# Attention steps placed behind the gate and up products of an eight-core transformer block

### What is the reference?

```python
xn = layernorm(x)                                     # x: 4 x 2048 x 4096
q, k, v = heads(xn @ Wq), heads(xn @ Wk), heads(xn @ Wv)   # 32, 8, 8 heads of 128
q, k = rope(q), rope(k)
attn = softmax(causal(q @ k.T / sqrt(128)))
s = heads_joined(attn @ v) @ Wo
g = (xn @ w_gate.T) * s_gate                          # 11008 wide
u = (xn @ w_up.T) * s_up
f = ((silu(g) * u) @ w_down.T) * s_down
out = x + s * silu(f)
```

### What does the change do?

The attention stage is dissolved. After nearly each of the products of the gate and up jobs (all seven of a G job, five of a U job are open to it) TensorE does one step of scores or one group's transposes, and the weighted sum of two such places earlier. Scores have one pair of PSUM banks, the accumulators another, and bank_y and bank_z of the products are single banks now. SUMS has four slots of block sums instead of seven; K and V of one group of heads and two of the three exponential buffers lie in the rest. Gate's four Silus are done together behind the first copy of the up job, and their outputs stay in EA. The forms of the attention's result are made per two heads in a tail of RG, stored to a new HBM tensor (c_hbm), and loaded back into RG during the last segment of down, for output. Output's weight blocks are loaded in two parts. VectorE's order of sums and combinations is new in all stages.

```diff
-LAG = 4
+LAG = 2
+PERIOD = 63
+FIRST = 6
...
-        def bank_y(J):
-            return bank(2 + J % 2)
-
-        def bank_z(J):
-            return bank(4 + J % 2)
+        def bank_y():
+            return bank(2)
+
+        def bank_z():
+            return bank(3)
...
         def wsum(J, k):
-            s = (5 * J + k) % 7
-            return SUMS[:, s * 2048:s * 2048 + 128 * nchunk(J)]
+            o = (5 * J + k) % 4 * 2048
+            return SUMS[:, o:o + 128 * nchunk(J)]
...
+        PER_KV = len(STREAM) // KVH
+        HOSTS = [7 * i + k for i in range(2 * NP) for k in range(7) if i % 2 == 0 or k >= 2]
+        SC, TR = {}, {}
+        for kvh in range(KVH):
+            at = FIRST + PERIOD * kvh
+            for h in range(4 * kvh, 4 * kvh + 4):
+                for g in range(2):
+                    for jp in pairs(g):
+                        SC[pair_no(h, g, jp)] = HOSTS[at]
+                        at += 1
+                        if jp == 2 and (h % 4 or g):
+                            TR[2 * h + g - 1] = HOSTS[at]
+                            at += 1
+            TR[8 * kvh + 7] = HOSTS[at + 3]
+        S_AT = {v: n for n, v in SC.items()}
+        T_AT = {v: G for G, v in TR.items()}
+        PV_AT = {HOSTS[HOSTS.index(v) + LAG]: n for n, v in SC.items()}
...
+        KV0 = 4 * 2048
+        kbuf = SUMS[:, KV0:KV0 + 2048]
+        vbuf = SUMS[:, KV0 + 2048:KV0 + 2048 + 2080].rearrange("p (j c) -> p j c", c=130)
+
+        def acc(i):
+            return PS[:, 3072 + i * 256:3072 + i * 256 + 129]
+
+        accs = PS[:, 3072:4096].rearrange("p (i c) -> p i c", c=256)
+        ctr = PSb[:, 4096:4608].rearrange("p (i c) -> p i c", c=128)
...
-            return tail2(n % 7)
-
-        def ctx_blk(h, g):
-            k = {(0, 0): 6, (0, 1): 5, (1, 0): 1, (1, 1): 4}[h % 2, g]
-            return RG[:, k * REG + (h // 2) * 512:k * REG + (h // 2 + 1) * 512]
+            if n % 3 == 2:
+                return EAb[:, 4096:5120]
+            o = KV0 + 4128 + (n % 3) * 1024
+            return SUMS[:, o:o + 1024]
...
+        def head_form(k, c0, n):
+            if k == 6 and c0 >= 9:
+                return SUMS[:, KV0 + (c0 - 9) * 512:KV0 + (c0 - 9 + n) * 512]
+            if k == 5 and c0 >= 11:
+                return SUMS[:, KV0 + (c0 - 4) * 512:KV0 + (c0 - 4 + n) * 512]
+            u = (SEGP[-1] + SEGN[-1] + c0) % RING
+            return RG[:, k * REG + u * 512:k * REG + (u + n) * 512]
...
+            def raw_rest(J):
+                eng.wait_ge(p_out[J % 2], 16 * 8 * NSEG)
+                eng.dma_start(raw(J)[:, 6144:8192], wo[J - J_O, :, 6144:8192]).then_inc(raw_end[J % 2], 16)
+
+            def c_load(k, c0, n):
+                eng.dma_start(head_form(k, c0, n).rearrange("p (c j) -> p c j", j=512),
+                              c_hbm[c0:c0 + n, :, k * 512:(k + 1) * 512].rearrange("c p j -> p c j")).then_inc(h_in[k], 16)
+
             for J in range(J_D, J_O):
                 s, q = seg_of(J), (J - J_D) % 16
-                raw_load(J + 2)
+                if J == J_O - 1:
+                    for k in range(6):
+                        eng.wait_ge(S["pe_prod"], 7 * J + k + 1)
+                        c_load(k, 9, 2)
+                        if k < 5:
+                            c_load(k, 11, 5)
+                        if k == 2:
+                            raw_rest(J_O)
+                    raw_load(J_O + 1)
+                    raw_rest(J_O + 1)
+                else:
+                    raw_load(J + 2)
+                if s == NSEG - 1 and 1 <= q < 8:
+                    c_load(q - 1, 0, 9)
+                    if q == 6:
+                        c_load(5, 11, 5)
+                    elif q == 7:
+                        c_load(6, 9, 7)
...
+            def ctx_store(c):
+                eng.wait_ge(S["dv_cs"], 4 * (c + 1))
+                eng.dma_start(c_hbm[c, :, :].rearrange("p (k j) -> p k j", j=512),
+                              RG.rearrange("p (k r) -> p k r", r=REG)[:, :, 16 * KB + 512:16 * KB + 1024]
+                              ).then_inc(S["c_out"], 16)
...
+            for J in range(J_GU, J_D):
+                for k in range(7):
+                    at = slot(J, k)
+                    if k == 1 and kind(J) == "G" and J > J_GU:
+                        h_store((J - J_GU) // 2 - 1)
+                    G = G_AT.get(at - 1)
+                    if G is not None and G % 2 == 1:
+                        if G // 2 + 2 < NH:
+                            eng.wait_ge(S["pe_sc"], 12 * (G // 2 + 1))
+                            q_load(G // 2 + 2)
+                        if G % 8 == 7 and G // 8 + 1 < KVH:
+                            eng.wait_ge(S["pe_pv"], PER_KV * (G // 8 + 1))
+                            kv_load(G // 8 + 1)
+                    G = T_AT.get(at - 2)
+                    if G is not None and G % 4 == 3:
+                        ctx_store(G // 4)
+            h_store(NP - 1)
...
+                elif J == J_O:
+                    eng.wait_ge(h_in[k], 16 * (9 if k == 6 else 10))
+                base = SEGP[seg_of(J)] if kind(J) == "D" else 0
                 for c in range(nchunk(J)):
-                    u = (SEGP[seg_of(J)] + c) % RING if kind(J) == "D" else c
-                    if J == J_O and k == 0 and c == 15:
-                        eng.wait_ge(S["dv_cs"], 4 * 16)
-                    mm = eng.matmul(out, lhs[:, c * 128:(c + 1) * 128], opnd(k, u),
+                    rhs = head_form(k, c, 1) if kind(J) == "O" else opnd(k, (base + c) % RING)
+                    mm = eng.matmul(out, lhs[:, c * 128:(c + 1) * 128], rhs,
                                     start=(first and c == 0), stop=(c == nchunk(J) - 1),
                                     skip_group_check=True)
                 mm.then_inc(S["pe_prod"], 1)
+                if J_GU <= J < J_D:
+                    host(slot(J, k))
+
+            def scores(n):
+                h, g, jp = STREAM[n]
+                ql = skip(g, jp)
+                if n % 12 == 0:
+                    eng.wait_ge(q_in[h % 2], 16 * (h // 2 + 1))
+                if n % PER_KV == 0:
+                    eng.wait_ge(S["kv_in"], 32 * (h // 4 + 1))
+                if n >= 1:
+                    eng.wait_ge(S["ac_exp"], n)
+                if turns_before(SC[n]):
+                    eng.wait_ge(S["dv_ctx"], turns_before(SC[n]))
+                for m in range(2):
+                    ko = key_at(2 * jp + m)
+                    mm = eng.matmul(PS[:, (4 + m) * 512 + ql:(5 + m) * 512], kbuf[:, ko:ko + 128],
+                                    qbuf(h)[:, g * 512 + ql:(g + 1) * 512], start=True, stop=True)
+                mm.then_inc(S["pe_sc"], 1)
+
+            def weighted(n):
+                h, g, jp = STREAM[n]
+                G = 2 * h + g
+                ql = skip(g, jp)
+                if n == 0:
+                    eng.wait_ge(S["dv_one"], 1)
+                if masked(g, jp):
+                    eng.wait_ge(S["dv_mask"], masks_upto(h, g, jp))
+                else:
+                    eng.wait_ge(S["ac_exp"], n + 1)
+                if jp == 0 and G >= 1:
+                    eng.wait_ge(S["dv_nrm"], 2 * G)
+                for m in range(2):
+                    vo = jp + (0 if m else 8)
+                    for i in range(ql // 128, 4):
+                        mm = eng.matmul(acc(i), ptp(n)[:, m * 512 + i * 128:m * 512 + (i + 1) * 128],
+                                        vbuf[:, vo, 0:129],
+                                        start=(jp == 0 and m == 0 and i % 2 == 0),
+                                        stop=(m == 1 and i % 2 == 1 and jp == (i if g == 0 else 4 + i)))
+                mm.then_inc(S["pe_pv"], 1)
+
+            def turn(G):
+                eng.wait_ge(S["dv_nrm"], 2 * G + 2)
+                eng.wait_ge(S["ac_exp"], scores_before(TR[G]))
+                if G >= 1:
+                    eng.wait_ge(S["dv_ctx"], G)
+                for i in range(4):
+                    mm = eng.transpose(ctr[:, i, :], cq(G)[:, i * 128:(i + 1) * 128], iden_t[:])
+                mm.then_inc(S["pe_ctr"], 1)
+
+            def host(at):
+                if at in S_AT:
+                    scores(S_AT[at])
+                elif at in T_AT:
+                    turn(T_AT[at])
+                if at in PV_AT:
+                    weighted(PV_AT[at])
 
...
-                if J >= 2:
-                    eng.wait_ge(S["dv_c"], 3 * (J - 2) + 1)
-                product(J, 1, bank_y(J), wsum(J, 0), True)
+                if J >= 1:
+                    eng.wait_ge(S["dv_c"], 3 * (J - 1) + 1)
...
+            def silus(J):
+                p = (J - J_GU) // 2
+                if p == 0:
+                    eng.wait_ge(S["const_in"], 80)
+                for a, t in BLOCKS:
+                    wait_result(eng, J, a, t)
+                    eng.activation(gact(J, a, t), result(J, a, t), AF.Silu,
+                                   scale=sgT_t[:, 2 * p + a:2 * p + a + 1]).then_inc(S["ac_g"], 1)
+
```

(162 more changed lines are left out.)

341 lines of the change are left out of this document (111 added, 230 removed).

### Where does the old version spend its time?

One profiled execution on the slowest core, in us unless ns is written; L12 is line 12 of the kernel. 1 busy time (PEld: TensorE's weight loads), 2 busy tenths in 40 slices (PEclk: granted clock), 3 DMA queues, 4 the chain that ended last, 5 costly groups with the idle time before them and its releaser, 6 DMA issues.

```text
span 4809.8 us, 64618 instructions; the slowest of 8 cores (4771.3 to 4809.8 us)
## 1 busy us (share of the span) xinstructions
PE 4716.3 (98%) x23920; PEld 2228.4 (46%) x23920; DVE 2320.7 (48%) x3391; ACT 1057.0 (22%) x1608; POOL 168.4 (4%) x283
## 2 busy tenths in 40 slices
PE   7999999999999999999999999999999999899999
PEld 4444444444444444444444444444444444665444
DVE  5321677644444444444444443445555555555555
ACT  3200100111111111111111111331111134886000
POOL 0000000000000000000000000101001000000000
PEclk8899999999999999999999999999999999999999
DMA  8622355555555555555555555979888777212886
GB/s 143 126 55 41 77 109 109 108 103 111 102 110 102 110 103 110 102 110 102 109 102 110 102 110 121 218 160 222 190 208 208 189 176 164 59 43 54 194 200 173
DMA packets 185582, 606.55 MB, mean 126 GB/s; under 512 B 46880, under 2 KB 106016, under 8 KB 157888
## 3 DMA queue, kind: packets, MB, share of 16 engines
q0 software_dynamic: 43536, 410.67, 46.9%
q1 hardware_dynamic: 141744, 191.77, 12.2%
HBM read 858.63 MB, written 114.95 MB: 202 GB/s over the span
## 4 chain that ended last, share of the span: by engine, by line
PE 92%; ACT 3%; DMA 2%; issue 1%; DVE 1%; ACTq 0%; DVEq 0%; POOLq 0%; SPq 0%
PE PS L579 79%; PE PS L543 5%; PE PS L519 5%; ACT RG L795 3%; PE PS L643 2%; PE PS L664 1%; DMA SUMS<-x_tiles 1%; DMA RAW<-wd 1%; PE PS L509 1%; DVE bnst L811 0%; DMA MISC<-q_hbm 0%; DMA RG<-h_hbm 0%; PE PS L679 0%; DVE SUMS L866 0%; DVE SUMS L868 0%
## 5 line engine op out<-in xcount | busy, mean ns | idle before, releaser
L579 PE MATMUL PS<-RG,SUMS 128*128 128x512 bf16 x12880 | 2849.9, 379 | 12.1 <-ACT EA L748 9.6
L579 PEld LDWEIGHTS PS<-RG,SUMS 128*128 128x128 bf16 x12880 | 1259.9, 98 | 1537.7 <-issue 24.0
L579 PE MATMUL PS<-RG,RAW 128*128 128x512 bf16 x5152 | 1176.6, 379 | 0.4 <-DMA RG<-h_hbm 0.2
L860 DVE TENSOR_TENSOR SUMS<-RAW 128x2048 bf16<-128x2048 bf16 (+2 forms) x198 | 203.1, 1026 | 1312.1 <-DMA RAW<-wg 448.2
L579 PEld LDWEIGHTS PS<-RG,RAW 128*128 128x128 bf16 x5152 | 503.9, 98 | 608.5 <-issue 1.0
L748 ACT ACTIVATE EA<-PS 128x512 f32<-128x512 f32 x198 | 117.9, 595 | 1111.7 <-PE PS L579 1090.3
L754 ACT ACTIVATE EA<-PS 128x512 f32<-128x512 f32 x198 | 118.2, 597 | 994.9 <-PE PS L579 994.9
L795 ACT ACTIVATE RG<-PS 128x1024 bf16<-128x1024 f32 (+3 forms) x384 | 293.7, 809 | 52.0 <-PE PS L643 50.7
L959 DVE TENSOR_TENSOR EA<-EA,PS 128x512 f32<-128x512 f32 x198 | 135.5, 684 | 241.2 <-PE PS L579 241.1
L963 DVE TENSOR_TENSOR EA<-EA 128x512 f32<-128x512 f32 x198 | 136.4, 689 | 212.4 <-ACT EA L754 212.2
L519 PE MATMUL PS<-RAW,RG 128*128 128x512 bf16 x896 | 215.0, 404 | 3.6 <-DMA RAW<-wv 3.6
(11 more groups left out here) (88 smaller groups left out, 2005.2 us busy)
## 6 DMA issues: line engine op xcount, KB each, us to landing
RAW<-wg POOLq DMA_DIRECT2D x43, 2048.0 KB, 13.9
RAW<-wu POOLq DMA_DIRECT2D x43, 2048.0 KB, 14.5
RAW<-wd POOLq DMA_DIRECT2D x64, 1152.0 KB, 10.9
p_hbm<-RAW SPq DMA_DIRECT2D x80, 512.0 KB, 7.0
h_hbm<-RG SPq DMA_DIRECT2D x43, 896.0 KB, 7.8
RAW<-wq POOLq DMA_DIRECT2D x16, 2048.0 KB, 15.3
RAW<-p_hbm SPq DMA_DIRECT2D x64, 512.0 KB, 5.3
RAW<-wo POOLq DMA_DIRECT2D x16, 2048.0 KB, 17.0
```

What stands on the lines that cost most here:

```text
L579: mm = eng.matmul(out, lhs[:, c * 128:(c + 1) * 128], opnd(k, u), start=(first and c == 0), stop=(c == nchunk(J) - 1), skip_group_check=True)
L860: eng.tensor_add(dst, rblk(J, 1), rblk(J, 3)).then_inc(S["dv_ws"], 1)
```

### How long did it take before?

| | |
|---|---|
| median time | 4791.78 us |
| profiled execution | 4811.46 us, span of its slowest core 4809.8 us |
| spans of the eight cores | 4771.3 to 4809.8 us |
| TensorE busy | 4716.3 us (98%) |
| VectorE busy | 2320.7 us (48%) |
| ScalarE busy | 1057.0 us (22%) |
| chain that ended last | TensorE 92%, ScalarE 3%, DMA 2% |
| mean over the span, HBM | 202 GB/s |

### Did it help?

The kernel now needs 1.1% less time.

The changed kernel takes 4730.75 to 4741.98 us in three executions, against 4791.74 us and 4791.78 us before. The ratio is 0.9885, with a 95% interval of 0.9856 to 0.9914: about 55 us, or 1.2%, faster. In some executions of every kernel here the cores of one die ran slower at a lower granted clock; they are left out of all times, and the run with VectorE's order altered is read on its cores 4 to 7 for that reason.

A forecast was written before the change was run, and what follows sets the result against it. The prediction kept all TensorE work and took attention's waits as removed: 4792 us before, less 85 of waiting, plus 13 for insertions and 8 of stall, gave 4728 us, between 4700 and 4765 us.

The forecast's parts named there:

- the mechanism: Gate and up: attention's steps go behind products of about 3.5 us, exponentials need at most 1.02 us, so the waits vanish.
- the stall at the seam: From down to output: some 10 MB must come in within about 38 us at about 200 GB/s; 5 to 10 us, once.
- the price of the insertions: Gate and up: switching at about 448 inserted attention steps costs about 0.03 us each, 13 us added.
- The dense estimate: Attention's TensorE work: scores about 124 us, weighted matmuls about 129, transposes about 14; about 267 us in all, kept.
- About 85 us is waiting, on ScalarE above all: Attention stage before: of 352 us, about 85 us is TensorE waiting, chiefly for exponentials; the change should remove it.
- The strongest way to the other side: Gate and up: VectorE's in-order queue comes late, one score bank pair holds TensorE up; 134 us instead of 13, about 4849 us.

### Why was the prediction right or wrong?

**The direction and the mechanism held; the step that failed is the stall at the seam.** I forecast 4728 us, 1.3% faster, from 4700 to 4765 us; the changed kernel takes 4730.75 to 4741.98 us, 1.2% faster. The sum had "5 to 10 us of stall, once" where down ends and output begins, put in as 8 us, and the stage of output grew by 20.3 us. That the total came out only 9 us low is partly luck: the stall was 12 us too small, the price of the insertions 6 us too large, and down, which was not in the sum, came out 3 us longer.

**The main cause of the gain.** Attention by itself took 351.7 us (median of the cores), of which TensorE needs some 270: steps of scores, exponentials and weighted sums waited for each other. Behind gate's and up's products the same matmuls add 274.3 us to that stage (core 3, 2078.9 to 2353.2 us), so about 75 us of waiting is gone. With a product of 16 matmuls, 3.45 us, between two steps, exponentials of 1.02 us and the mask end before their reader comes. Cutting the changed kernel's exponentials to 128 columns in each half, which takes 164 us off ScalarE, moves gate and up by only 0.4 us: nothing there waits for ScalarE. The new order of VectorE's sums is not the cause: the time up to gate's start is 903.7 and 903.3 us.

**The dense estimate was good.** I had put attention's TensorE work at 267 us from the distances of starts, with 56 ns for a weighted matmul of 129 columns, and the 274.3 us bear it out. The Trainium skill, "TensorE: Matmul & The Clock Gate", section "Back-to-back issue gap", puts an isolated matmul of 128 columns at 134 cycles, which at 2.4 GHz is about 56 ns. The trace agrees: eight of 129 columns take 0.45 us. The same section of the Trainium skill gives about 81 ns for each matmul of 128 columns in a sustained stream of weight loads and matmuls. That is not what the trace shows, and the measurement decides. By 81 ns the 2,304 weighted matmuls alone would be about 187 us, an estimate from the Trainium skill's figure, and not 129.

**"About 448 insertions, say 0.03 us each, 13 us": too much.** 274.3 less 267 leaves 7 us, 16 ns an insertion, and even these are mostly no price of switching. By the distances of starts on core 3, attention's matmuls start late in 14 places, by 4.6 us in total. The six that stand in the profile as waits, 2.4 us, are for the block that VectorE normalises at the end of a group.

**"About 85 us is waiting, on ScalarE above all": right, but a faster ScalarE alone would not have removed it.** From the starts of the matmuls on core 5, 84 us of attention were over the dense work, 63 us of them ahead of score products, where the exponential is awaited. With the exponentials of the kernel before cut short, its attention still took 318.4 us. The stall ahead of the score products fell to 16 us, and the one ahead of transposes, which await VectorE's normalised block, rose from 8.5 to 20 us. Several engines were in the loop, and a faster ScalarE uncovers the next. Moving the work away from the loop took all but 7 us of it at once.

**"5 to 10 us of stall, once" at the seam: this step failed.** Output took 411.3 us against 391.0, 20.3 us more. The term counted the bytes that must land for the products, about 10 MB in 38 us at about 200 GB/s; by these figures they take 50 us, so 12 us of stall and not 8. Yet that part was not what went wrong: TensorE's waits for these operands and weights were 1.4, 2.9 and 0.7 us on core 3. What the term left out is the small loads of the first output job, x and the gate operand. They were issued 14.9 us after down's last product, when down's last stores had landed; before, the attention stage lay over those stores and the loads were issued 1.7 us ahead of output. And they took 28.0 and 29.8 us to land beside the big loads, against 3.8 and 4.6 us before. VectorE stood 17.3 us at the first step that reads them, and the next job's block sums, behind it in the same queue, came 6.3 and 4.5 us late for TensorE, which then ran at a granted clock of 0.75 for 23 us. That these loads are the main cause is shown by the run in which the gate operand came three jobs early and x was left out: output took 398.1 us, 13 us less. Making the block sums ahead of those steps left output at 408.5 to 411.6 us on four cores: the wait came one job later. The other 7 of the 20 us are not divided by a run.

The Trainium skill, "PSUM — Partial Sum Buffer", section "Engine vs sequencer instructions", says that VectorE's queue is strictly first in, first out. The trace agrees: TensorE was multiplying with the second job's weights from 4344.80 us on, but the first block sum of these weights started at 4353.25 us, right behind the two steps that had been held up (4351.84 and 4352.64 us).

**Down was not in the sum, and its total is hardly changed.** It took 1056.2 us against 1053.1 (medians), and these 3 us are not shown to be the change's, as cores 0 to 3 had a granted clock of 0.81 in parts of it. One cost is shown: output's operands were loaded in seven jobs in a row of its last segment. On core 4, at a granted clock of 1.00, that segment took 221.3 us before and 224.6 after, and 217.6 with the same loads spread over 13 jobs. By which step the loads in a row hold TensorE up is not shown. Down as a whole then took 1044.6 us, 8 us less than before; which part of the change gives these is not shown. The spread loads made output 3.7 us longer, so little of it reaches the kernel's time.

**The strongest way to the other side did not come.** I had feared that masks, normalising and copies in VectorE's queue would hold up the single pair of score banks, at 0.3 us in each of 448 places, 134 us. All that the insertions cost over their dense work is 7 us.

The account on core 3: -0.4 + 274.3 + 10.0 - 348.9 + 20.9 = -44.1 us; by the medians of the cores down's share is 3 instead of 10 and attention's 351.7, which makes -54 us.

### What carries over to other kernels?

A stage whose engines wait for each other in a loop is worth its span less its dense TensorE time, and that time is read from the distance of starts, not from busy time, which showed 309.72 of 348.90 us where 267 were needed. Interleaving it with long independent products took nearly the whole difference here, and a shorter step on one engine only a part, as the next engine comes up. When such a stage vanishes, look at what it had covered: here it had covered down's last stores, which the next small loads await, and gave DMA an almost free time before output. Loads that used to land in 4 us were then issued 15 us into the stage and landed in 29 us beside the big ones, with an in-order engine waiting for them.

### What did the runs show of the hardware?

Switching between a long product and a short foreign group of matmuls is nearly free: the 448 insertions cost 7 us over the dense estimate, at most 16 ns each. Records of matmuls can hide waiting: with the exponentials cut short, TensorE's busy time in attention on core 5 fell from 311.21 to 287.14 us with the same matmuls. After standing 6.3 and 4.5 us, TensorE ran at a granted clock of 0.75 over 23 us (4354.7 to 4378.0 us), and 16 matmuls took 5.89 us instead of 3.61. And the landing time of a small load rose more than sixfold, from 4.6 to 29.8 us, with a DMA share of 1.01 and 238 GB/s moved over 29.5 us and 1.03 and 176 GB/s over the next 9.9 us.
